# Row maxima beside attention: pieces of up to 1024 columns in one two-bank PSUM buffer in place of pieces of up to 512 in two one-bank buffers

## The chip, the core and the metric

The kernel runs on one core of a Trainium2 chip. The metric is the device time of one execution in microseconds (us), and the number to beat or lose to is the median of several executions of the kernel before. The engines are named as in the profile: PE (TensorE's matmuls; PEld are its weight loads), DVE (VectorE), ACT (ScalarE), POOL (GpSimd) and SP (SyncE, which only issues transfers here).

## What is computed

The reference is one block of a transformer: a modulated layer norm, causal attention with 16 query heads in 4 key/value groups, a residual, a second modulated layer norm and a soft mixture of experts. Only the attention matters here, for a batch of 2 and 2048 tokens:

```python
attn = jnp.einsum('bikgd,bjkd->bkgij', qg, k) * scale
attn = jnp.where(causal, attn, jnp.finfo(dt).min)
p = jax.nn.softmax(attn.astype(jnp.float32), axis=-1).astype(dt)
out = jnp.einsum('bkgij,bjkd->bikgd', p, v)
```

The softmax needs the maximum of every score row. The kernel finds all row maxima of a group of 4 heads before it attends that group.

## The kernel before

The program loops over the batch (`b`, twice), and inside it over the 4 key/value groups (`g`). For each group there is an attend stage, a loop over the 4 heads `h`. Attend stage `g` does two things at once: it computes exponentials and weighted values for group `g`, and it computes the score rows of group `g + 1` once more in the other orientation (rows of queries along the partitions) so that DVE can take their maxima. The last group of a batch has no next group, so only 3 of 4 attend stages carry maxima: 2 x 3 x 4 = 24 heads. The maxima of group 0 are taken in a stage of their own ahead of the first attend stage (line 981), in pieces of up to 1024 columns in four buffers of two PSUM banks each.

One head is a list written out by hand, the same on every engine, of `NS` = 22 steps, since there are `NU` = 20 units of scores (up to 1024 columns each) and the values run `LAG` = 2 steps behind. In step `k`:

- PE first computes the pieces of the next group's score rows that `WITH_STEP[k]` lists (line 1332, through `score_rows`, lines 1267 and 1270; the second is a mask product on the diagonal block), then the scores of unit `k + 2` (lines 1299 and 1302), then the values of unit `k - 2` (line 1319, up to 16 small products).
- ACT takes the exponential of unit `k` (line 630) and, at a few steps, copies finished outputs out of PSUM (line 619).
- The low part of the exponential is subtracted out either by POOL (line 499, 12 of the 20 units) or by DVE (line 956, the 8 units `k` = 1, 3, 6, 8, 11, 13, 16, 18; units 1 and 11 are 384 columns wide, unit 18 is 896, the others 1024).
- DVE, in step `k`, first does its subtraction if the unit is its own, and then the maxima of the pieces of that step (line 927, `take_maximum`). A short reciprocal (line 946) comes four times per head.

There are `NA` = 40 pieces per head, at most 512 columns wide. They use PSUM banks 6 and 7 in turn. DVE counts `a_max` up once for each piece it has reduced, with a start value of 2, so PE may write piece `m` once piece `m - 2` has been reduced; PE counts `a_ps` up for each finished piece. Banks 0 to 3 hold the scores and banks 4 and 5 the values, so there is no third bank for the maxima.

Of the kernel before, what the change touches and what calls it, by code (L numbers as in the profile page):

```python
# [19 lines left out]
AX = mybir.AxisListType  # L20

P = 128
B, T, D = 2, 2048, 512
H, HKV = 16, 4
DH = D // H
G = H // HKV
KT = D // P
NT = T // P
# [7 lines left out]
BANK = 512  # L36
# [30 lines left out]
UNITS = score_units()  # L67
NU = len(UNITS)
LAST = [max(k for k, u in enumerate(UNITS) if u[0] == j) for j in range(4)]
MAX_UNITS = [(i, p) for i in range(NT) for p in range(i // 4 + 1)]  # L70
NA = len(MAX_UNITS)

ON_POOL = [[(k % 5 in (0, 2, 4) if g < HKV - 1 else k % 4 == 1) for k in range(NU)] for g in range(HKV)]
# [19 lines left out]
def first_width(i, p):  # L93
    return min((i + 1) * P - p * 2 * BANK, 2 * BANK)
# [14 lines left out]
def program(nc, x, wq, bq, wk, bk, wv, bv, wo, gamma, beta, mu, scale, w1, b1, w2, b2, cond, wmod, cos_tab, sin_tab, out):  # L109
# [4 lines left out]
    with keep:  # L114
# [6 lines left out]
        ps = keep.enter_context(nc.psum_tensor("ps", [P, 8, BANK], F32))  # L121
# [19 lines left out]
        row_max = sb("row_max", [P, G, NT, 4], F32)  # L141
# [134 lines left out]
        a_ps, a_max, c_dve, c_ps, c_act, c_row = (sem(n) for n in ("a_ps", "a_max", "c_dve", "c_ps", "c_act", "c_row"))  # L276
# [454 lines left out]
        def _(dve):  # L731
# [22 lines left out]
            for b in range(B):  # L754
                for j in range(4):
                    m = b * 4 + j
# [62 lines left out]
            set_up = steps[0]  # L819


            dve.sem_inc(a_max, 2)
            dve.sem_inc(first_max, 4)
            dve.sem_inc(hp_done, 2)
            dve.sem_inc(t_lo, 2)
# [1 line left out]
            with dve.Fori(0, B) as b:  # L827
# [94 lines left out]
                def take_maximum(g, h, m):  # L922

                    i, p = MAX_UNITS[m]
                    w = min((i + 1) * P - p * BANK, BANK)
                    dve.wait_ge(a_ps, ((b * (HKV - 1) + g - 1) * G + h) * NA + m + 1)
                    dve.reduce_max(row_max[:, h, i, p:p + 1], ps[:, 6 + m % 2, 0:w], AX.X).then_inc(a_max, 1)  # L927

                def maxima_row(g):
                    u = b * HKV + g  # L930
                    if g == 0:
                        dve.wait_ge(first_max, (b + 1) * (G * NF) + 4)
                    else:
                        dve.wait_ge(a_max, (b * (HKV - 1) + g) * (G * NA) + 2)
                    dve.reduce_max(max_sb[:, :], row_max[:, :, :, :].rearrange("p h i a -> p (h i) a"), AX.X).then_inc(c_dve, 1)
                    dve.wait_ge(c_dve, 2 * u + 1)
                    dve.tensor_scalar(neg_max[:, :], max_sb[:, :], -1.0, None, ALU.mult).then_inc(c_dve, 1)
# [56 lines left out]
                with dve.Fori(0, NT // 2) as i:  # L994
                    for r in range(2):
                        n = b * NT + i * 2 + r
# [4 lines left out]
                    for r in range(2):  # L1001
                        n = b * NT + i * 2 + r
# [172 lines left out]
        def _(pe):  # L1175
# [4 lines left out]
            for j in range(2):  # L1180
                for kd in range(KT):
                    at = (j * KT + kd) * B
                    for k in range(KT):
                        mm = pe.matmul(ps[:, 0, at:at + B], wmod_sb[:, k, j * D + kd * P:j * D + (kd + 1) * P], c_s[:, k, :],
                                       start=(k == 0), stop=(k == KT - 1))
# [31 lines left out]
            with pe.Fori(0, B) as b:  # L1217
                with pe.Fori(0, NT // 2) as i:
                    for r in range(2):

                        n = b * NT + i * 2 + r
# [41 lines left out]
                def score_rows(g, h, i, p, bank):  # L1263

                    w = min((i + 1) * P - p * BANK, BANK)
                    diagonal = p == i // 4
                    mm = pe.matmul(ps[:, bank, 0:w], q_stack[0:SROWS, g % 2, h, i * P:(i + 1) * P], k_stack[0:SROWS, g % 2, p * BANK:p * BANK + w],  # L1267
                                   start=True, stop=not diagonal)
                    if diagonal:
                        mm = pe.matmul(ps[:, bank, w - P:w], identb[:, :], mask_qk[:, :], start=False, stop=True)  # L1270
                    return mm
# [6 lines left out]
                def attend(g):  # L1278

                    u = b * HKV + g  # L1280
                    pe.wait_ge(c_row, (u + 1) * 16)

                    pe.wait_ge(tr_done, (b * HKV + min(g + 2, HKV)) * NT + 2)

                    pe.wait_ge(ot_done, u * 4 + 1)
                    settle(pe)
                    with pe.Fori(0, G) as h:
                        n = u * G + h

                        def scores(k):  # L1290
                            j, tiles = UNITS[k]

                            pe.wait_ge(exp_done, n * NU + k + 1)
                            at = 0
                            for kt, q0 in tiles:
                                diagonal = kt >= 4 * j
                                bank, col = 2 * (k % 2) + at // BANK, at % BANK
                                at += QC - q0
                                mm = pe.matmul(ps[:, bank, col:col + QC - q0], k_stack[:, g % 2, kt * P:(kt + 1) * P],  # L1299
                                               q_stack[:, g % 2, h, j * QC + q0:(j + 1) * QC], start=True, stop=not diagonal)  # L1300
                                if diagonal:
                                    mm = pe.matmul(ps[:, bank, col:col + P], identb[:, :], mask_kq[:, :], start=False, stop=True)
                            mm.then_inc(s_ps, 1)

                        def values(k):
                            j, tiles = UNITS[k]
                            if k == 0 or UNITS[k - 1][0] != j:

                                pe.wait_ge(o_evac, n * 4 + j + 1)
                            if ON_POOL[g][k]:  # L1310
                                pe.wait_ge(lo_pool, pool_units(b, g, h, k) + 1)
                            else:
                                pe.wait_ge(lo_dve, dve_units(b, g, h, k) + 1)
                            at = 0
                            for kt, q0 in tiles:
                                for qt in range(q0 // P, 4):

                                    for part in (p_hi, p_lo):
                                        mm = pe.matmul(ps[:, 4 + j % 2, qt * VW:(qt + 1) * VW], part[:, k % 4, at:at + P], v_stack[:, g % 2, kt, :],  # L1319
                                                       start=(kt == 0 and qt == 0 and part is p_hi),  # L1320
                                                       stop=(kt == 4 * j + 3 and part is p_lo), skip_group_check=True)
                                    at += P
                            mm.then_inc(pv_done, 1)

                        scores(0)
                        scores(1)
                        for k in range(NS):
                            if g + 1 < HKV:
                                for m in WITH_STEP[k]:

                                    pe.wait_ge(a_max, ((b * (HKV - 1) + g) * G + h) * NA + m + 1)
                                    score_rows(g + 1, h, *MAX_UNITS[m], 6 + m % 2).then_inc(a_ps, 1)
                            if k + 2 < NU:
                                scores(k + 2)
                            if k >= LAG:
                                values(k - LAG)
# [31 lines left out]
                with pe.Fori(0, NT // 2) as i:  # L1368
                    for r in range(2):

                        n = b * NT + i * 2 + r
# [157 lines left out]
```

## Time and profile before

| what | value |
|---|---|
| runs (3), median | 3456.69 us |
| runs, lowest to highest | 3454.78 to 3458.37 us |
| profiled execution, its span from the first to the last instruction | 3459.2 us |
| profiled execution, its own time apart from the span | not listed; the span is taken for it, 2.5 us above the median of the runs |
| PE busy, share of the span | 2707.8 us, 78% |
| DVE busy, share of the span | 2182.2 us, 63% |
| ACT busy, share of the span | 1203.3 us, 35% |
| POOL busy, share of the span | 1113.3 us, 32% |
| mean granted TensorE clock | 0.860 |

A busy share is a mean over stages that have different limits, so it doesn't say what an attend stage waits for. The granted clock is given as a share of full speed: 1.00 is 2.4 GHz and 0.50 is 1.2 GHz. A matmul's duration in a row includes its way through the array, so two matmuls that follow each other overlap in the rows. A row of the timeline with "x4" merges four instructions of one kind, and its duration runs from the first start to the last end.

### The profile page before, as it was taken

To read this page: it belongs to the slowest core of one execution; us is meant where nothing else is said; L and a number is where in the kernel's file an instruction comes from. 1 tells how busy PE (TensorE), PEld (TensorE's weight loads), DVE (VectorE), ACT (ScalarE), POOL (GpSimd) and SP (SyncE) were. 2 spreads that over 40 slices of the span, in tenths; PEclk is the share of its full clock that TensorE was granted. 3 is DMA by queue.
4 is the path that set the end of the run, shared out by engine and by line. 5 is a ranking of instruction groups with operands and counts; after the bars stand their busy time and mean duration, and the time that the engine had idled before them with its cause. 6 is when DMAs were issued, how large, how long until landed. Compare 5 with 4: busy or idle time off the path is not lost.

```text
span 3459.2 us, 65407 instructions
## 1 busy us (share of the span) xinstructions
PE 2707.8 (78%) x21712; PEld 1546.5 (45%) x21712; DVE 2182.2 (63%) x3482; ACT 1203.3 (35%) x1764; POOL 1113.3 (32%) x887
## 2 busy tenths in 40 slices
PE   6377778777752999999947787777877179999898
PEld 3334455554521455534423355455554045554344
DVE  3898878888768333323549888887876843333244
ACT  1203545455613333322212254544554133333221
POOL 0003647465532000004620165564654200000265
PEclk9668889888985999978976698998988689999699
DMA  5100000000030111113430000000002001111243
GB/s 182 49 0 2 0 1 1 1 1 0 0 122 3 58 61 45 61 61 95 144 92 1 1 1 1 1 0 1 0 1 91 31 33 59 61 45 64 70 132 122
DMA packets 96719, 146.42 MB, mean 42 GB/s; under 512 B 28200, under 2 KB 53288, under 8 KB 94792
## 3 DMA queue, kind: packets, MB, share of 16 engines
q1 hardware_dynamic: 96296, 140.48, 12.2%
q10 hardware_dynamic: 288, 4.19, 0.3%
q8 instruction: 78, 1.28, 0.1%
q14 instruction: 57, 0.47, 0.0%
HBM read 90.00 MB, written 54.53 MB: 42 GB/s over the span
## 4 chain that ended last, share of the span: by engine, by line
PE 61%; DVE 18%; issue 11%; ACT 3%; DVEq 2%; DMA 2%; POOL 2%; ACTq 0%; POOLq 0%; SPq 0%
PE ps L1397 10%; PE ps L1420 10%; PE ps L1267 8%; PE ps L1299 5%; PE ps L1319 5%; DVE row_max L927 5%; PE ps L1498 4%; PE ps L1501 4%; PE ps L1499 3%; ACT p L630 2%; DVE row_max L981 2%; PE ps L1478 2%; PE ps L1477 2%; PE ps L1410 2%; DVE rot L885 1%
## 5 line engine op out<-in xcount | busy, mean ns | idle before, releaser
L630 ACT ACTIVATE p<-ps 128x1024 f32<-128x1024 f32 (+2 forms) x640 | 563.6, 896 | 380.0 <-PE ps L1319 331.6
L499 POOL TENSOR_TENSOR p_lo<-p 128x1024 f16<-128x1024 f32 (+2 forms) x328 | 579.3, 1775 | 306.1 <-ACT p L630 304.4
L927 DVE TENSOR_REDUCE row_max<-ps 128x512 f32 (+1 forms) x960 | 550.8, 605 | 121.0 <-PE ps L1270 80.6
L1267 PE MATMUL ps<-qk_t 96*128 96x512 f16 (+3 forms) x1280 | 465.9, 413 | 164.6 <-DVE row_max L927 126.5
L542 POOL TENSOR_TENSOR o_th<-o_th,mu_l 128x512 f32<-128x512 f32 x128 | 195.4, 1553 | 1035.2 <-DMA o_th<-logits_scratch 1035.2
L956 DVE TENSOR_TENSOR p_lo<-p 128x1024 f16<-128x1024 f32 (+2 forms) x312 | 425.3, 1376 | 80.2 <-ACT p L630 80.2
L1299 PE MATMUL ps<-qk_t 97*128 x1280 | 400.0, 387 | 62.0 <-ACT p L630 47.1
L1319 PE MATMUL ps<-v_stack,p 128*128 128x65 f16 x4352 | 373.9, 200 | 18.5 <-POOL p_lo L499 11.5
L1319 PE MATMUL ps<-v_stack,p_lo 128*128 128x65 f16 x4352 | 371.6, 199 | 0.0
L1319 PEld LDWEIGHTS ps<-v_stack,p 128*128 128x128 bf16 x4352 | 329.0, 102 | 84.9 <-POOL p_lo L499 20.2
L1319 PEld LDWEIGHTS ps<-v_stack,p_lo 128*128 128x128 f16 x4352 | 312.2, 102 | 43.8 <-issue 7.5
L1107 DVE TENSOR_TENSOR o_tl<-ps,o_tl 128x512 f16<-128x512 f32 x128 | 85.5, 689 | 380.8 <-ACT o_tl L684 380.8
L1420 PE MATMUL ps<-xln_h,o_tl 128*128 128x512 f16 x1024 | 320.2, 379 | 0.0
L1267 PEld LDWEIGHTS ps<-qk_t 96*128 x1280 | 126.3, 107 | 344.8 <-issue 158.8
L1168 DVE TENSOR_TENSOR o_tl<-o_th 128x512 f16<-128x512 f32 x128 | 170.1, 1333 | 123.4 <-ACT o_th L726 110.9
L475 POOL TENSOR_TENSOR rot<-qkv,cos 128x320 f32<-128x320 f32 x64 | 58.4, 913 | 577.5 <-DVE qkv L878 577.5
L1498 PE MATMUL ps<-xln_h,o_th 128*128 128x512 f16 x512 | 194.4, 380 | 17.0 <-DVE o_tl L1168 17.0
L1397 PE MATMUL ps<-xn_th,mu_h 128*128 128x512 f16 x512 | 197.2, 385 | 11.8 <-ACT o_th L679 7.6
L1397 PE MATMUL ps<-xn_tl,mu_h 128*128 128x512 f16 x512 | 197.1, 385 | 0.0
L1397 PE MATMUL ps<-xn_th,mu_l 128*128 128x512 f16 x512 | 197.1, 385 | 0.0
L1499 PE MATMUL ps<-xln_l,o_th 128*128 128x512 f16 x512 | 194.8, 381 | 0.0
L1420 PE MATMUL ps<-xln_l,o_tl 128*128 128x512 f16 x512 | 194.0, 379 | 0.0
(210 smaller groups left out, 4640.2 us busy)
## 6 DMA issues: line engine op xcount, KB each, us to landing
logits_scratch<-l_st SPq DMA_DIRECT2D x64, 512.0 KB, 3.4
o_th<-logits_scratch SPq DMA_DIRECT2D x128, 256.0 KB, 2.9
x_scratch<-xf SPq DMA_DIRECT2D x32, 256.0 KB, 2.0
w_sb<-in_L_ffn_W_dram SPq DMA_DIRECT2D x32, 256.0 KB, 2.7
o_th<-in_L_ffn_W_dram SPq DMA_DIRECT2D x32, 256.0 KB
mu_h<-x_scratch SPq DMA_DIRECT2D x8, 1024.0 KB, 7.8
out_dram<-mu_l SPq DMA_DIRECT2D x8, 1024.0 KB, 5.7
wmod_sb<-in_L_wmod_dram SPq DMA_DIRECT2D x4, 1536.0 KB, 11.5
```

The costliest lines, as they stand in the source:

```text
L499: pool.tensor_tensor(p_lo[:, k % 4, 0:w], p32[:, k % 4, 0:w], p_hi[:, k % 4, 0:w], ALU.subtract).then_inc(lo_pool, 1)
L542: pool.tensor_tensor(l_in[:, e % RING, :], l_in[:, e % RING, :], token_max[:, c * BANK:(c + 1) * BANK], ALU.subtract).then_inc(d_done, 1)
L630: act.activation(p32[:, k % 4, 0:w], scores_of(k, w), ACT.Exp, scale=SM_SCALE).then_inc(exp_done, 1)
L927: dve.reduce_max(row_max[:, h, i, p:p + 1], ps[:, 6 + m % 2, 0:w], AX.X).then_inc(a_max, 1)
L956: dve.tensor_tensor(p_lo[:, k % 4, 0:w], p32[:, k % 4, 0:w], p_hi[:, k % 4, 0:w], ALU.subtract).then_inc(lo_dve, 1)
L1267: mm = pe.matmul(ps[:, bank, 0:w], q_stack[0:SROWS, g % 2, h, i * P:(i + 1) * P], k_stack[0:SROWS, g % 2, p * BANK:p * BANK + w], start=Tr ...
L1299: mm = pe.matmul(ps[:, bank, col:col + QC - q0], k_stack[:, g % 2, kt * P:(kt + 1) * P], q_stack[:, g % 2, h, j * QC + q0:(j + 1) * QC], s ...
L1319: mm = pe.matmul(ps[:, 4 + j % 2, qt * VW:(qt + 1) * VW], part[:, k % 4, at:at + P], v_stack[:, g % 2, kt, :], start=(kt == 0 and qt == 0 ...
L1397: mm = pe.matmul(ps[:, q, :], left[:, k, bass.ts(t, S)], right[:, k, q * BANK:(q + 1) * BANK], start=(m == 0), stop=(m == 3 * KT - 1))
L1420: mm = pe.matmul(ps[:, 6, :], num_t[:, r, left, a, :], (xln_h, xln_l)[right][:, a, :], start=(a == 0 and left == right), stop=(a == NT - 1 ...
L1498: pe.matmul(ps[:, t % NB, :], c_hi[:, r, at], so_h[:, e, :], start=(e == 0), stop=False)
L1499: pe.matmul(ps[:, t % NB, :], c_hi[:, r, at], so_l[:, e, :], start=False, stop=False)
```

## The change

The list of pieces `MAX_UNITS` becomes that of the first stage: 24 pieces per head, up to 1024 columns wide. Banks 6 and 7 together are one buffer. PE writes a piece with one or two calls of `score_rows`, one for each bank, and counts `a_ps` up once; DVE reduces both banks with one instruction into `row_max[..., 2 * p]`. The start value of `a_max` falls from 2 to 1, so PE may write piece `m` once piece `m - 1` has been reduced. `WITH_STEP` is computed from `NA` as before and now lists one piece for each step, except for two pieces in step 10 and in step 21. The columns that are multiplied and reduced are the same.

```diff
-MAX_UNITS = [(i, p) for i in range(NT) for p in range(i // 4 + 1)]
+MAX_UNITS = [(i, p) for i in range(NT) for p in range(i // 8 + 1)]
 NA = len(MAX_UNITS)
...
-            dve.sem_inc(a_max, 2)
+            dve.sem_inc(a_max, 1)
...
                     i, p = MAX_UNITS[m]
-                    w = min((i + 1) * P - p * BANK, BANK)
+                    w = first_width(i, p)
                     dve.wait_ge(a_ps, ((b * (HKV - 1) + g - 1) * G + h) * NA + m + 1)
-                    dve.reduce_max(row_max[:, h, i, p:p + 1], ps[:, 6 + m % 2, 0:w], AX.X).then_inc(a_max, 1)
+                    dve.reduce_max(row_max[:, h, i, 2 * p:2 * p + 1],
+                                   ps[:, 6:8, :].rearrange("p a n -> p (a n)")[:, 0:w], AX.X).then_inc(a_max, 1)
...
-                        dve.wait_ge(a_max, (b * (HKV - 1) + g) * (G * NA) + 2)
+                        dve.wait_ge(a_max, (b * (HKV - 1) + g) * (G * NA) + 1)
...
                                     pe.wait_ge(a_max, ((b * (HKV - 1) + g) * G + h) * NA + m + 1)
-                                    score_rows(g + 1, h, *MAX_UNITS[m], 6 + m % 2).then_inc(a_ps, 1)
+                                    i, p = MAX_UNITS[m]
+                                    for a in range(-(-first_width(i, p) // BANK)):
+                                        mm = score_rows(g + 1, h, i, 2 * p + a, 6 + a)
+                                    mm.then_inc(a_ps, 1)
```

## Rows read from the trace of the kernel before

**Rows 1.** Groups of instructions, whole span: line, engine, count | busy us, mean ns | idle before

```profile
L927 DVE TENSOR_REDUCE row_max<-ps 128x512 f32 (+1 forms) x960 | 550.8, 605 | 121.0 <-PE ps L1270 80.6 <-PE ps L1267 34.2 <-issue 0.7
L1267 PE MATMUL ps<-qk_t 96*128 96x512 f16 (+3 forms) x1280 | 465.9, 413 | 164.6 <-DVE row_max L927 126.5 <-DVE row_max L981 25.2 <-ACT qk_t L603 2.6
```

**Rows 2.** Windows, one head each: length, busy PE, PEld, DVE, ACT, POOL; granted clock; DMA

```profile
345.06:385.42 40.36, 32.70 (x387) 20.73 (x386) 32.87 (x54) 20.21 (x25) 25.34 (x20) 0.87 0.00 0
...
543.73:580.83 37.10, 30.16 (x386) 19.09 (x385) 33.02 (x53) 18.93 (x24) 25.46 (x20) 0.95 0.00 0
...
2486.00:2525.30 39.30, 32.44 (x383) 20.53 (x380) 33.11 (x54) 18.94 (x25) 25.50 (x20) 0.87 0.00 0
```

**Rows 3.** Groups of instructions in the one head 543.7 to 580.8

```profile
L956 DVE TENSOR_TENSOR p_lo<-p 128x1024 f16<-128x1024 f32 (+2 forms) x8 | 10.9, 1368 | 0.6 <-ACT p L630 0.6
L946 DVE RECIPROCAL o_rec<-o_un 128x4 f32<-128x4 f32 x4 | 0.7, 169 | 0.0
```

**Rows 4.** Timeline of DVE in that head: start us, us, engine, line, count, idle before

```profile
553.80 0.56 DVE L927 TENSOR_REDUCE row_max<-ps 128x384 f32 x1 [0.50 <-PE ps L1270]
...
563.40 0.53 DVE L956 TENSOR_TENSOR p_lo<-p 128x384 f16<-128x384 f32 x1
...
565.81 1.94 DVE L956 TENSOR_TENSOR p_lo<-p 128x1024 f16<-128x1024 f32 x1
567.68 2.56 DVE L927 TENSOR_REDUCE row_max<-ps 128x512 f32 x4
...
571.52 1.22 DVE L956 TENSOR_TENSOR p_lo<-p 128x1024 f16<-128x1024 f32 x1
```

**Rows 5.** Timeline of PE in that head

```profile
553.44 0.22 PE L1270 MATMUL ps<-mask_qk,identb 128*128 128x128 bf16 x1
...
554.42 0.60 PE L1267 MATMUL ps<-qk_t 96*128 96x512 f16 x2
...
568.41 0.39 PE L1267 MATMUL ps<-qk_t 96*128 96x512 f16 x1 [1.37 <-DVE row_max L927]
569.01 0.39 PE L1267 MATMUL ps<-qk_t 96*128 96x512 f16 x1 [0.21 <-DVE row_max L927]
...
570.17 0.22 PE L1267 MATMUL ps<-qk_t 96*128 96x128 f16 x1
570.23 0.22 PE L1270 MATMUL ps<-mask_qk,identb 128*128 128x128 bf16 x1
```

**Rows 6.** The chain that ended last, part of that head: start us, us, what

```profile
551.25 0.70 DVE row_max L927
...
552.08 0.39 PE ps L1267
...
553.66 0.43 PE ps L1299 x2
554.09 0.48 PE ps L1319 x16
```

**Rows 7.** Groups on DVE in the first maxima stage, 191.5 to 271.5: by width, then together

```profile
L981 DVE TENSOR_REDUCE row_max<-ps 128x1024 f32 x40 | 47.9, 1215 | 0.0
L981 DVE TENSOR_REDUCE row_max<-ps 128x128 f32 x8 | 2.3, 282 | 3.3 <-PE ps L1270 3.3
...
L981 DVE TENSOR_REDUCE row_max<-ps 128x1024 f32 (+4 forms) x96 | 79.6, 905 | 3.4 <-PE ps L1270 3.3
```

**Rows 8.** Windows: first maxima stage, a head without maxima, two parts of the head

```profile
211.50:231.50 20.00, 16.57 (x56) 5.74 (x56) 20.00 (x26) 0.00 (x0) 0.00 (x0) 0.59 0.00 0
853.70:879.20 25.50, 21.03 (x244) 13.73 (x243) 15.17 (x14) 18.54 (x23) 9.87 (x8) 0.71 0.01 2
544.00:547.60 3.60, 1.86 (x14) 0.77 (x11) 2.60 (x4) 3.20 (x4) 3.35 (x4) 0.99 0.00 0
547.60:550.60 3.00, 2.95 (x24) 1.91 (x25) 2.47 (x4) 0.00 (x1) 1.32 (x1) 0.50 0.00 0
```

**Rows 9.** Timeline of PE in another head: two 512-column products at the lower clock

```profile
645.10 1.06 PE L1299 MATMUL ps<-qk_t 97*128 x2
```

## The prediction

> **What bounds the kernel now.** I read the groups of instructions of the whole span first. They show two engines that wait for each other: DVE's maxima take 550.8 us in 960 instructions and stand idle 121.0 us before them, nearly all of it for PE's score rows, while PE stands idle 164.6 us before those rows, 126.5 of it for the maxima [rows 1]. So I looked next at windows of one head each. In a head of 37.10 us DVE is busy 33.02, PE 30.16, POOL 25.46 and ACT 18.93 [rows 2]: DVE is the fullest engine, idle for only 4.08 us. ACT and POOL have slack. The timelines show how DVE stays so full. In the stretch from 565.81 it does a subtraction and then four maxima of 512 columns in one run without a gap [rows 4], because PE refills one bank (568.41, 569.01) while DVE still reads the other [rows 5]. The two banks are what hides PE's piece and both handovers behind DVE's work.
>
> **What the change removes.** DVE's maxima per head fall from 40 instructions of 605 ns mean [rows 1], 24.20 us, to 24. The widths of the 24 are exactly those of the first maxima stage, where they have a mean of 905 ns, 1024 columns taking 1215 ns and 128 taking 282 [rows 7]: 24 x 0.905 = 21.72 us. The change thus takes 2.48 us of instructions out of each head, 60 us over 24 heads. PE multiplies the same columns; 16 waits per head fall away and cost nothing measurable beside the next part.
>
> **What it adds.** Each piece now waits for the maximum just before it, and each maximum for the piece just before it. After a maximum ends, DVE gets its next piece only after: the signal to PE, 0.13 us (a maximum ends at 551.25 + 0.70 = 551.95, the matmul starts at 552.08 [rows 6]; where the weights are in place already it is 0.04, as 568.41 after the first of the maxima from 567.68 shows, so 0.04 to 0.13; I take 0.13, since a piece that waits must load its weights too); the piece itself, 0.60 us for two products of 512 columns and 0.28 for 128 columns with the mask product behind them, which adds 0.05 to 0.06, so 0.65 for 1024 columns with the mask [rows 5], the widths between on the line between these, 0.053 for each 128 columns; and the signal back, 0.14 us (the mask product ends at 553.44 + 0.22 = 553.66, the maximum starts at 553.80 [rows 4, 5]). For 1024 columns that is 0.87 us in which DVE has nothing to do, unless it has a subtraction to do in that step, which comes ahead of the maximum in its list and covers it.
>
> Only 8 of the 22 steps have one. I number the pieces of a head 0 to 23. Pieces 1, 3, 6, 8, 12, 14, 17 and 19 are covered; piece 0 lies at the change of heads; the 15 others (2, 4, 5, 7, 9, 10, 11, 13, 15, 16, 18, 20 to 23) stand bare. Their handovers cost 15 x 0.27 = 4.05 us. Their matmuls, in that order: 0.39, 0.49, 0.54, 0.65, 0.28, 0.60, 0.33, 0.39, 0.44, 0.60, 0.60, 0.60, 0.60, 0.60, 0.65, together 7.76. To these come 0.34 in step 11, where the subtraction has only 384 columns and lasts 0.53 [rows 4] against 0.87; 0.2 in step 9, whose piece of 128 columns comes round faster (0.83) than PE's own 0.11 + 0.43 + 0.48 for piece, scores and values [rows 6]; and 0.46 at the change of heads, where piece 0 must wait for piece 23's maximum: 0.55 less the end of the reciprocal. DVE's idle time becomes 4.05 + 7.76 + 0.34 + 0.2 + 0.46 = 12.8 us.
>
> DVE's work in a head: 21.72 for maxima, 10.9 for subtractions, 0.7 for reciprocals [rows 3], less some 1.4 where neighbours overlap (about 0.07 to 0.08 at a seam, as 565.81 + 1.94 against 567.68 [rows 4], at some 18 seams) = 31.9. The head comes to 31.9 + 12.8 = 44.7 us in place of 37.1, so 7.6 us more, and over 24 heads 182 us.
>
> What queues behind the waiting matmul on PE are the scores of unit k + 2 and the values of unit k - 2. They come later, but with the piece they need 0.43 + 0.43 + 0.48 = 1.34 us of a round of 0.87 + 1.215 = 2.09, so they fit while DVE reduces; and what waits for them, ACT's exponentials and POOL's subtractions, is less loaded per unit of time than before. DVE's own subtraction needs an exponential whose scores were issued two steps before, 2.9 us back at the most (piece, scores, values 1.4 with a handover of 0.3 and the exponential), while two rounds take 2.4 to 4.6: it stays covered. The attend stages without maxima, the first maxima stage and everything behind run the same instructions; I cost them at nothing.
>
> **The clock.** This is the one term that the rows leave open. Within the head the granted clock was 0.99 in the 3.6 us in which PE was busy for 1.86, and 0.50 in the 3.0 us that followed [rows 8]. In the first maxima stage, where PE only feeds DVE, it was 0.59; in one attend head without maxima 0.71 [rows 8]; in heads with maxima 0.95 with 37.10 us and 0.87 with 39.30 and 40.36 [rows 2]. After the change PE does the same work in a longer head, so it lies between these. A bare piece has some 0.35 us of columns that double at the lower clock (0.60 becomes 1.06 for 1024 [rows 5, 9]). If a head spent 30% of its time at the lower clock, that is 15 x 0.3 x 0.35 = 1.6 us; the heads before lose about 1.2 us in the mean by the same (38.3 against 37.1; 38.3 is the mean over the 18 heads that are not first in their stage, of which [rows 2] shows the first, one in the middle and the last). I add the difference, 0.4 us a head, 10 us in all, and bound it by 0.59 throughout: 82% of the time at the lower clock against 10% in the head at 0.95, 15 x 0.72 x 0.35 = 3.8 us a head, 91 us.
>
> **The sum.** 3459.2 + 182 + 10 = 3651 us against the profiled span; the median of the runs lies 2.5 us lower, so about 3649.
>
> **A rule on the other side, and one on mine.** Larger instructions serve a saturated DVE by [rows 2] and [rows 7]. The Trainium skill, "Perfetto Trace Analysis", section "Optimizing Scalar/DVE Operations", says so too: grouping into larger operations helps throughput where the engine is saturated, with about 125 ns of overhead per instruction on PSUM. By it, as an estimate, 16 x 24 x 0.125 = 48 us would be gained, in place of the 60 of the rows. Against it stands the section "Optimizing Tensor Performance" of the same page, which wants independent matmul groups to rotate through different PSUM banks so that the evacuation of one overlaps the next; here the rotation is what goes, and the run of four maxima without a gap is what it gave.
>
> **Rivals.**
> - Faster: DVE stays the bound and loses only its per-instruction cost. For it speaks 33.02 busy of 37.10. It would need PE's refill to stay hidden, and gives 3457 - 60 = 3397. It decides as long as the idle time added per head is below 2.5 us, that is below about 3 bare pieces of 0.8; I count 15. Chance 0.04.
> - No change: the idle time added balances the 2.5 us, because PE reaches the piece much earlier than I think. The wait on `a_max` forbids it. 3457, chance 0.03.
> - The clock falls as in the first maxima stage: 3649 + 81 = 3730 (91 in place of the 10). For it: PE idles in every round. Against it: at the lower clock PE's 1.34 us of columns become 2.7 and fill the round, so it isn't idle any more. Chance 0.15.
> - Slower, but less: DVE's subtractions vary from 1.22 to 1.94 us for the same 1024 columns [rows 4]. With POOL's spread over a longer head they may all come to 1.22; 384 columns took 0.53. That takes up to 2.6 us off a head, and handovers of 0.04 take 15 x 0.09 = 1.4 more: together 96 us, 3553 at the end, some 3600 for half of it. Chance 0.13.
>
> **How the numbers follow.** My forecast, bare pieces at about the clock of now, has 0.65, with its own range 3605 to 3695. The range of 3590 to 3730 leaves out the first two rivals (0.07), about half of the last (0.06) and the upper end of the clock's (0.05). The bound for no change is 0.2%, 6.9 us, about what a measurement of this kernel can tell. Slower 0.93, same 0.03, faster 0.04.
>
> **What would show it.** After the change line 927 should have 576 instructions of about 905 ns. Its idle time should rise from 121 us to about 330 (121 + 24 x 8.7, the 12.8 less the 4.1 of now), released by lines 1267 and 1270, with gaps of about 0.87 us before maxima of 1024 columns; where line 956 runs just ahead, there should be no gap. A head should take about 45 us with DVE busy for 32. PE's idle time before line 1267 that line 927 ends should rise to about 308 us (126.5 + 182). The first maxima stage and the attend stages without maxima should not move. I am wrong if DVE's runs keep touching, if heads are shorter than 42 us, or if the granted clock in them falls below 0.8.

## The result, and the profile after the change

The changed kernel took 3655.09 us (median of 4 runs, 3653.24 to 3656.02) against 3457.53 us for the kernel before (4 runs, 3454.78 to 3477.83). The ratio is 1.0563, with a 95% interval of 1.0535 to 1.0592: slower, 6 us above the forecast of 3649. The profiled execution has a span of 3651.3 us, which is 192.1 more than the 3459.2 of before; the forecast was 192 more.

The groups of instructions over the whole span, after, answer to [rows 1], and L957 and L982 to the subtractions and the first maxima (lines 956 and 981 before). Columns: count | busy us, mean ns | idle us just before them, and what ended it.

```profile
L927 DVE TENSOR_REDUCE row_max<-ps 128x1024 f32 (+4 forms) x576 | 524.8, 911 | 390.1 <-PE ps L1271 252.7 <-PE ps L1268 136.9
L1268 PE MATMUL ps<-qk_t 96*128 96x512 f16 (+3 forms) x1280 | 446.1, 433 | 295.3 <-DVE row_max L927 268.1 <-DVE row_max L982 21.3 <-ACT qk_t L603 2.6
...
L957 DVE TENSOR_TENSOR p_lo<-p 128x1024 f16<-128x1024 f32 (+2 forms) x312 | 389.1, 1259 | 71.5 <-ACT p L630 71.0
...
L982 DVE TENSOR_REDUCE row_max<-ps 128x1024 f32 (+2 forms) x192 | 159.1, 902 | 6.7 <-PE ps L1271 6.5
```

DVE's idle time before the maxima went from 121.0 to 390.1 us, 269.1 more, and PE's before the score rows that a maximum ends from 126.5 to 268.1. Each engine now stands while the other works. The whole account can be kept on DVE. Its subtractions stood like this in the same view of the kernel before:

```profile
L956 DVE TENSOR_TENSOR p_lo<-p 128x1024 f16<-128x1024 f32 (+2 forms) x312 | 425.3, 1376 | 80.2 <-ACT p L630 80.2
```

The maxima's busy time fell by 26.0 (550.8 to 524.8). The subtractions' fell by 36.2 and the idle time before them by 8.7. 269.1 - 26.0 - 36.2 - 8.7 = 198.2, of which 192.1 reach the span. The 192 first maxima outside the attend stages are where they were, at 159.1 us.

One more reading, of the maxima's row. The maxima before were 960 x 605 ns = 580.8 us laid end to end, but busy for only 550.8: 30 us were overlaps between neighbours that touched. After, 576 x 911 ns = 524.7 and the busy time is 524.8. No maximum follows another without a gap any more.

Windows of one head each, after, with the columns of [rows 2]: three of the 12 heads that are second or third in their stage, and the sum and means over the 12.

```profile
353.97:401.87 47.90, 35.48 (x386) 22.14 (x384) 30.86 (x37) 20.52 (x26) 25.01 (x20) 0.79 0.00 0
...
2403.31:2448.90 45.59, 33.75 (x386) 20.66 (x384) 30.38 (x38) 19.02 (x24) 25.25 (x20) 0.84 0.00 0
...
2628.88:2672.80 43.92, 31.18 (x388) 19.62 (x386) 30.13 (x37) 19.01 (x25) 25.27 (x20) 0.93 0.00 0
sum 555.84, PE 410.19 PEld 253.72 DVE 367.65 ACT 233.95 POOL 301.17; mean PE 34.18 PEld 21.14 DVE 30.64 ACT 19.50 POOL 25.10
```

A head takes 46.32 us in the mean (555.84 / 12), with DVE busy for 30.64 and so idle for 15.68, against the 4.08 of 37.10 in [rows 2] and 5.17 in the mean of the same 12 heads before. The three heads differ by 4 us. DVE's busy time hardly changes between them; what changes is the granted clock (0.79, 0.84, 0.93) and with it DVE's idle time (17.04, 15.21, 13.79).

The timeline of DVE in the head from 2403.31 shows the gaps (start us, us, instruction, [idle before it <- what ended it]).

```profile
2404.21 0.29 DVE L927 TENSOR_REDUCE row_max<-ps 128x128 f32 x1 [0.61 <-PE ps L1271]
2404.69 0.56 DVE L957 TENSOR_TENSOR p_lo<-p 128x384 f16<-128x384 f32 x1 [0.18 <-ACT p L630]
2405.91 0.43 DVE L927 TENSOR_REDUCE row_max<-ps 128x256 f32 x1 [0.67 <-PE ps L1271]
...
2409.64 0.68 DVE L927 TENSOR_REDUCE row_max<-ps 128x512 f32 x1
2411.10 0.82 DVE L927 TENSOR_REDUCE row_max<-ps 128x640 f32 x1 [0.79 <-PE ps L1271]
...
2417.95 1.21 DVE L957 TENSOR_TENSOR p_lo<-p 128x1024 f16<-128x1024 f32 x1
2419.08 1.22 DVE L927 TENSOR_REDUCE row_max<-ps 128x1024 f32 x1
...
2430.63 0.69 DVE L927 TENSOR_REDUCE row_max<-ps 128x512 f32 x1 [0.65 <-PE ps L1271]
2432.21 1.22 DVE L927 TENSOR_REDUCE row_max<-ps 128x1024 f32 x1 [0.89 <-PE ps L1268]
...
2445.19 1.23 DVE L927 TENSOR_REDUCE row_max<-ps 128x1024 f32 x1 [1.31 <-PE ps L1268]
2447.76 1.23 DVE L927 TENSOR_REDUCE row_max<-ps 128x1024 f32 x1 [1.34 <-PE ps L1271]
```

At 2432.21 a bare piece of 1024 columns costs DVE 0.89 us; the prediction had 0.87. At 2419.08 the same width costs nothing, since the subtraction of 1.21 us lay ahead of it while PE refilled the banks. At 2445.19 and 2447.76, where the granted clock is 0.50, bare pieces cost 1.31 and 1.34 us. Compare the run of four maxima without a gap in [rows 4].

### The profile page after: what moved, and what is told of

The parts are those of the page before. It is cut to its first block, busy times and chain, and to the rows that moved or that the text cites. A ratio compares the mean times of both kernels' runs of the same rounds, so it can differ in the third digit from the quotient of the medians.

```text
span 3651.3 us, 63871 instructions
## 1 busy us (share of the span) xinstructions
PE 2772.1 (76%) x21712; PEld 1573.7 (43%) x21712; DVE 2123.1 (58%) x3098; ACT 1205.1 (33%) x1764; POOL 1105.3 (30%) x887
## 4 chain that ended last, share of the span: by engine, by line
PE 56%; DVE 23%; issue 12%; ACT 3%; DVEq 2%; POOL 2%; DMA 2%; ACTq 0%; POOLq 0%; SPq 0%
PE ps L1401 9%; PE ps L1424 9%; DVE row_max L927 8%; PE ps L1268 8%; PE ps L1300 4%; PE ps L1320 3%; PE ps L1502 3%; PE ps L1505 3%; PE ps L1503 3%; DVE p_lo L957 3%; ACT p L630 2%; DVE row_max L982 2%; PE ps L1482 2%; PE ps L1481 2%; PE ps L1414 2%
## 5 line engine op out<-in xcount | busy, mean ns | idle before, releaser
L927 DVE TENSOR_REDUCE row_max<-ps 128x1024 f32 (+4 forms) x576 | 524.8, 911 | 390.1 <-PE ps L1271 252.7
L1268 PE MATMUL ps<-qk_t 96*128 96x512 f16 (+3 forms) x1280 | 446.1, 433 | 295.3 <-DVE row_max L927 268.1
L1300 PE MATMUL ps<-qk_t 97*128 x1280 | 439.6, 419 | 53.4 <-ACT p L630 40.7
L957 DVE TENSOR_TENSOR p_lo<-p 128x1024 f16<-128x1024 f32 (+2 forms) x312 | 389.1, 1259 | 71.5 <-ACT p L630 71.0
L1320 PE MATMUL ps<-v_stack,p 128*128 128x65 f16 x4352 | 393.9, 204 | 15.3 <-POOL p_lo L499 10.9
L1320 PE MATMUL ps<-v_stack,p_lo 128*128 128x65 f16 x4352 | 390.1, 203 | 0.0
L1320 PEld LDWEIGHTS ps<-v_stack,p 128*128 128x128 bf16 x4352 | 349.3, 105 | 89.3 <-issue 23.5
L1320 PEld LDWEIGHTS ps<-v_stack,p_lo 128*128 128x128 f16 x4352 | 331.7, 105 | 44.1 <-issue 9.5
L1268 PEld LDWEIGHTS ps<-qk_t 96*128 x1280 | 101.8, 109 | 459.1 <-issue 225.9
L1300 PEld LDWEIGHTS ps<-qk_t 97*128 97x128 f16 x1280 | 127.2, 113 | 164.6 <-issue 90.1
```

Of the source, the lines that this page charges most:

```text
L927: dve.reduce_max(row_max[:, h, i, 2 * p:2 * p + 1], ps[:, 6:8, :].rearrange("p a n -> p (a n)")[:, 0:w], AX.X).then_inc(a_max, 1)
L957: dve.tensor_tensor(p_lo[:, k % 4, 0:w], p32[:, k % 4, 0:w], p_hi[:, k % 4, 0:w], ALU.subtract).then_inc(lo_dve, 1)
```

## The experiments

The theory on trial: a wide maximum is as cheap as forecast, and what costs is the rotation. With one buffer PE's refill and DVE's reduction take turns. The rivals are the width itself, the lower granted clock, and the steps in which no subtraction covers the refill. Ratios are against the kernel before, run on the same chip in the same series; its medians there were 3458.89 to 3460.40 us. "After" is the changed kernel, 3655.09 us.

**One bank, narrow pieces (3 rounds).** The kernel before with its 40 pieces of up to 512 columns, all in bank 6. Rotation goes, width and count stay.

```diff
-            dve.sem_inc(a_max, 2)
+            dve.sem_inc(a_max, 1)
...
-  dve.reduce_max(row_max[:, h, i, p:p + 1], ps[:, 6 + m % 2, 0:w], AX.X).then_inc(a_max, 1)
+  dve.reduce_max(row_max[:, h, i, p:p + 1], ps[:, 6, 0:w], AX.X).then_inc(a_max, 1)
...
-  score_rows(g + 1, h, *MAX_UNITS[m], 6 + m % 2).then_inc(a_ps, 1)
+  score_rows(g + 1, h, *MAX_UNITS[m], 6).then_inc(a_ps, 1)
```

> The kernel before with its 40 pieces of up to 512 columns, but all of them in one PSUM bank: the rotation goes, the width stays. If the lost rotation is the cause, every piece that has no subtraction ahead of its maximum stands bare: 31 of 40 pieces at 0.27 us of handovers and 0.38 us of matmul in the mean, 20 us of idle DVE in a head of now 4, so about 54 to 56 us a head and 3820 to 3900 us in all, worse than the change itself. If the wider instructions are the cause (a maximum of 1.2 us holds up what is behind it), the time is that of the kernel before, 3440 to 3480 us.

Measured: 4106.96 us (4102.29 to 4113.2), ratio 1.1857 (1.1832 to 1.1881). The group of the maxima in this kernel, whole span:

```profile
L927 DVE TENSOR_REDUCE row_max<-ps 128x512 f32 (+1 forms) x960 | 586.5, 611 | 771.8 <-PE ps L1267 476.0 <-PE ps L1270 292.4
```

The mechanism holds and its size was set too low. Idle time before the maxima is 771.8 us, 650.8 more than in [rows 1], and the kernel is 647 slower than before in the same series (3460.40). Nothing is wider, so width is not needed for the loss. The timeline of DVE in one head shows the same exchange as in the changed kernel, with 40 gaps possible in place of 24:

```profile
624.79 0.69 DVE L927 TENSOR_REDUCE row_max<-ps 128x512 f32 x1 [0.89 <-PE ps L1267]
625.40 1.22 DVE L956 TENSOR_TENSOR p_lo<-p 128x1024 f16<-128x1024 f32 x1
626.74 0.29 DVE L927 TENSOR_REDUCE row_max<-ps 128x128 f32 x1
627.92 0.69 DVE L927 TENSOR_REDUCE row_max<-ps 128x512 f32 x1 [0.89 <-PE ps L1267]
```

A refill of 512 columns costs 0.89 us here. By the terms of the prediction (0.13 + 0.39 + 0.14) it would be 0.66. The product in the middle is what is longer, as the timeline of PE shows: 0.60 us in place of 0.39, in a microsecond whose granted clock is 0.50.

```profile
627.17 0.60 PE L1267 MATMUL ps<-qk_t 96*128 96x512 f16 x1 [0.58 <-DVE row_max L927]
```

**A third bank, and its control (3 rounds).** To free bank 5, the products with the values are put into bank 4 alone; that by itself is the control. Then the 40 narrow pieces rotate over banks 5, 6 and 7.

```diff
-  mm = pe.matmul(ps[:, 4 + j % 2, qt * VW:(qt + 1) * VW]
+  mm = pe.matmul(ps[:, 4, qt * VW:(qt + 1) * VW]
-            act.sem_inc(o_evac, 2)
+            act.sem_inc(o_evac, 1)
... (this much is the control; the next lines are added to it)
+def max_bank(m):
+    return 6 if m == NA - 1 else 5 + m % 3
...
-            dve.sem_inc(a_max, 2)
+            dve.sem_inc(a_max, 3)
-  pe.wait_ge(a_max, ((b * (HKV - 1) + g) * G + h) * NA + m + 1)
-  score_rows(g + 1, h, *MAX_UNITS[m], 6 + m % 2).then_inc(a_ps, 1)
+  pe.wait_ge(a_max, ((b * (HKV - 1) + g) * G + h) * NA + m + 1 + (m in (1, NA - 1)))
+  score_rows(g + 1, h, *MAX_UNITS[m], max_bank(m)).then_inc(a_ps, 1)
```

> Control for the next run: the kernel before with the values of all four column blocks of a head in one PSUM bank in place of two in turn, so the next block's values wait until ACT has copied the last one out. The maxima keep their two banks. Four such waits in each of 32 heads, between nothing (hidden under DVE, which sets the pace of a head) and about 1 us each: 3457 to 3585 us, 3480 expected.

Measured: 3461.52 us (3453.97 to 3468.55), ratio 1.0008 (0.9996 to 1.0021). The values' second bank is worth nothing that can be measured.

> The control with the bank that came free given to the maxima: pieces of up to 512 columns in three banks in turn. If the number of buffers is what the time hangs on, the third still gains a little on the control, since DVE idles 4 us a head and PE waits for a maximum 5.9 us: 0.5 to 1.5 us a head, 12 to 36 us less than the control. If two banks already hide all that can be hidden, the same as the control within 10 us.

Measured: 3401.29 us (3396.5 to 3404.0), ratio 0.9831 (0.9815 to 0.9847): 60 us below the control, 1.7 times the upper end of what was expected, and 1.7% faster than the kernel before. The group of the maxima, whole span:

```profile
L932 DVE TENSOR_REDUCE row_max<-ps 128x512 f32 (+1 forms) x960 | 529.0, 599 | 72.3 <-PE ps L1275 63.2 <-PE ps L1272 4.3 <-issue 0.4
```

One head of it as a window, and a run of maxima in that head:

```profile
528.86:563.20 34.34, 27.26 (x390) 18.15 (x387) 32.59 (x54) 18.81 (x25) 26.58 (x21) 1.00 0.00 0
```

```profile
530.80 4.88 DVE L932 TENSOR_REDUCE row_max<-ps 128x512 f32 x8
```

Against the kernel before, idle time fell from 121.0 to 72.3 us and the busy time of the same 960 instructions from 550.8 to 529.0, as more of them touch: eight in a row here, four in [rows 4]. The head is 34.34 us long with DVE busy for 32.59, so 95% full. With 512-column pieces the number of rotating banks thus gives 4107 us for one, 3458 for two and 3401 for three.

**Wide pieces with part of the rotation (3 rounds).** The 24 wide pieces of the changed kernel over banks 5, 6 and 7: pieces above 512 columns are halved over banks 5 and 6, then 7 and 6, and so on. The outer bank is filled while DVE still reduces the piece before; only the middle one waits. The values stay in bank 4, as in the control, and DVE takes the maxima of both halves with one instruction. The lines below are against the changed kernel; those of the values' bank and of DVE's instruction are left out.

```diff
+PAIRS = ((5, 6), (7, 6))
...
-            dve.sem_inc(a_max, 1)
+            dve.sem_inc(a_max, 2)
...
-  for a in range(-(-first_width(i, p) // BANK)):
-      mm = score_rows(g + 1, h, i, 2 * p + a, 6 + a)
-  mm.then_inc(a_ps, 1)
+  w, at = first_width(i, p), 2 * p * BANK
+  part = w if w <= BANK else w // 2
+  for a in range(w // part):
+      if a:
+          pe.wait_ge(a_max, ((b * (HKV - 1) + g) * G + h) * NA + m + 2)
+      mm = score_part(g + 1, h, i, at + a * part, part, PAIRS[m % 2][a])
+  mm.then_inc(a_ps, 1)
```

> The changed kernel's 24 pieces of up to 1024 columns, but over three banks (the values in one bank, as in the control): a piece above 512 columns is halved over an outer bank and the middle one, even pieces outer bank 5, odd pieces outer bank 7. PE may fill the outer bank while DVE still reduces the piece before; only the half in the middle bank waits for it. So half the rotation comes back at the full width. If the lost rotation is the cost, the five bare pieces of up to 512 columns are filled ahead (0.55 to 0.71 us each) and the ten bare wide ones save about 0.2 us each: 5.2 us a head, 125 us, 3500 to 3560 us. If wide maxima cost by themselves, the time stays near the changed kernel's, 3640 to 3670 us.

Measured: 3501.14 us (3497.93 to 3506.29), ratio 1.0121 (1.0094 to 1.0147). The maxima now have two lines, L933 above 512 columns and L930 up to 512 (the row names only one form of it):

```profile
L933 DVE TENSOR_REDUCE row_max<-ps 128x1024 f32 (+3 forms) x384 | 430.6, 1121 | 154.3 <-PE ps L1284 80.0 <-PE ps L1281 72.8
...
L930 DVE TENSOR_REDUCE row_max<-ps 128x128 f32 x192 | 92.9, 484 | 56.6 <-PE ps L1284 56.2
```

And the timeline of DVE in one head:

```profile
577.10 0.68 DVE L930 TENSOR_REDUCE row_max<-ps 128x512 f32 x1
578.36 1.23 DVE L933 TENSOR_REDUCE row_max<-ps 128x1024 f32 x1 [0.59 <-PE ps L1281]
579.50 1.22 DVE L962 TENSOR_TENSOR p_lo<-p 128x1024 f16<-128x1024 f32 x1
580.65 0.81 DVE L933 TENSOR_REDUCE row_max<-ps 128x640 f32 x1
```

And that of PE, with the two halves of the piece that DVE reduces at 578.36 in one row:

```profile
577.31 0.90 PE L1281 MATMUL ps<-qk_t 96*128 96x512 f16 x2
```

Idle time before the maxima is 154.3 + 56.6 = 210.9 us, 179 less than in the changed kernel, and the time is 154 less, with the same 576 reductions at the same widths. That settles the main question: most of the loss comes back when half of each piece can be filled ahead. The gap that stays, 0.59 us before 1024 columns, is the half that can't: PE's row begins 0.47 us before the maximum from 577.10 ends and ends 0.15 before the next begins. With the same three banks, though, narrow pieces take 3401 us and these 3501. Three banks are three narrow buffers but only one and a half wide ones, which fits the difference; nothing else was tried on it.

**The subtractions split, to cover more steps (3 rounds).** In the changed kernel, DVE's subtractions of 896 and 1024 columns are cut in two: 512 columns in their own step, the rest ahead of the next step's maximum.

```diff
+  if in_two(k - 1):
+      low_part(k - 1, BANK, width(UNITS[k - 1][1])).then_inc(lo_dve, 1)
   if k < NU and not ON_POOL[g][k]:
       dve.wait_ge(exp_done, n * NU + k + 3)
-      dve.tensor_tensor(p_lo[:, k % 4, 0:w], p32[:, k % 4, 0:w], p_hi[:, k % 4, 0:w], ALU.subtract).then_inc(lo_dve, 1)
+      if in_two(k):
+          low_part(k, 0, BANK)
+      else:
+          low_part(k, 0, width(UNITS[k][1])).then_inc(lo_dve, 1)
```

> The changed kernel with DVE's six subtractions of 896 and 1024 columns per head done in two parts, the first 512 columns in their own step, the rest ahead of the maximum of the next step. Nothing else moves. If bare pieces are the cost, a part of about 0.68 us covers most of the 0.87 us of a refill in twice as many steps: about 0.5 us saved for each split subtraction, less about 0.12 us for the second instruction, so 2.2 us a head and 53 us in all, 3585 to 3625 us. If the cost lies elsewhere (width of the maxima, PE's clock), the six extra instructions a head only add: 3655 to 3680 us.

Measured: 3724.99 us (3716.99 to 3729.42), ratio 1.0751 (1.0726 to 1.0775): 70 us slower than after, where 30 to 70 less had been expected. A clear miss, and the two groups of DVE show of what kind:

```profile
L927 DVE TENSOR_REDUCE row_max<-ps 128x1024 f32 (+4 forms) x576 | 524.6, 911 | 335.1 <-PE ps L1279 201.7 <-PE ps L1276 131.6
L954 DVE TENSOR_TENSOR p_lo<-p 128x512 f16<-128x512 f32 (+3 forms) x456 | 517.1, 1142 | 72.4 <-ACT p L630 71.8
```

The covering did work: idle time before the maxima fell by 55.0 us, about what was hoped. But the subtractions' busy time rose from 389.1 to 517.1, by 128.0. 128.0 - 55.0 = 73, near the 70 measured. Some 20 of the 128 are the cut itself, as 144 times two instructions of 0.68 us stand in place of one of 1.22 (a sixth of them are a little narrower). Why the rest came can be read from the timelines of POOL and of DVE in one head.

```profile
2522.02 1.89 POOL L499 TENSOR_TENSOR p_lo<-p 128x1024 f16<-128x1024 f32 x1 [2.87 <-ACT p L630]
...
2543.18 1.89 POOL L499 TENSOR_TENSOR p_lo<-p 128x1024 f16<-128x1024 f32 x1 [1.71 <-ACT p L630]
...
2546.47 0.82 POOL L499 TENSOR_TENSOR p_lo<-p 128x384 f16<-128x384 f32 x1
```

```profile
2520.91 0.68 DVE L954 TENSOR_TENSOR p_lo<-p 128x512 f16<-128x512 f32 x1
2522.98 1.47 DVE L954 TENSOR_TENSOR p_lo<-p 128x512 f16<-128x512 f32 x1
...
2543.96 1.66 DVE L954 TENSOR_TENSOR p_lo<-p 128x512 f16<-128x512 f32 x1
2546.68 1.17 DVE L954 TENSOR_TENSOR p_lo<-p 128x512 f16<-128x512 f32 x1
```

A half takes 0.68 us when POOL is not subtracting. When it starts inside one of POOL's subtractions, it ends 0.54 to 0.56 us after that one ends: POOL ends at 2523.91, 2545.07 and 2547.29, and DVE's halves end at 2524.45, 2545.62 and 2547.85. So DVE's work does not run at a reduced rate meanwhile; it waits for POOL's whole instruction and then does its 512 columns. Cutting an instruction in two lets it be caught twice: of the 264 halves of 512 columns in the 24 heads, 167 begin inside one of POOL's subtractions and take 1.38 us in the mean, and the other 97 take 0.68. The Trainium skill, "SBUF — State Buffer", section "Who interferes with whom", states that a DVE instruction with two SBUF inputs contends with a GpSimd instruction that reads SBUF, and that what they contend for is held as an exclusive lock. The three ends above agree with it.

**Extra products on PE, in the kernel after and in the kernel before (3 and 5 rounds).** To raise the granted clock without touching the maxima, PE multiplies 248 columns into a corner of a values' bank that nobody reads; no part of the computation changes. In the first form there are 5 and 8 of these products in a head's first two steps and, in the changed kernel alone, 4 after most later steps; PE also waits, at the start of a head, until ACT has copied out the outputs of the head before. In the second form, in the changed kernel, there are 4 in nine chosen steps, none at the head's start, and no such wait.

```diff
+  def filler(count, fresh):
+      j = UNITS[max(k - LAG, 0)][0]
+      for _ in range(count):
+          pe.matmul(ps[:, 4 + j % 2, 260:508], identh[:, :], w_h[:, 0].rearrange("p g n -> p (g n)")[:, 0:248],
+                    start=fresh, stop=fresh, skip_group_check=True)
...
+  if g + 1 < HKV and k == 0:   # ahead of the pieces of step 0
+      pe.wait_ge(o_evac, n * 4 + 1)
...
+  if g + 1 < HKV and k == 0:
+      filler(5, True)
...
+  if g + 1 < HKV and k == 1:
+      filler(8, True)
+  if g + 1 < HKV and k >= LAG and k - LAG not in LAST:   # not in the kernel before
+      filler(4, False)
... (second form, in place of all these)
+  if g + 1 < HKV and k in (6, 8, 11, 15, 16, 17, 18, 19, 20):
+      filler(4)
```

> The changed kernel with extra products on PE whose results nobody reads, in unused columns of the values' banks: 5 and 8 of 248 columns at the head's first two steps and 4 at the end of most later steps, in heads with maxima only. It tests how much of the loss is PE's lower clock. In the changed kernel a head takes 44.05 us at a granted clock of 0.93 and 47.91 at 0.78; if the clock is a part of the loss, the filler brings the clock above 0.93 and the heads to 43 or 44 us, 60 to 80 us less in all, 3575 to 3595 us, although PE does 7 to 8 us of columns more per head. If the clock doesn't matter, the extra work is hidden in PE's waits or costs up to 30 us: 3650 to 3690 us.

Measured: 3639.89 us (3635.97 to 3645.34), ratio 1.0515 (1.0492 to 1.0538), 15 us less than after, above the one theory's range and under the other's.

> The kernel before with the same filler at the first two steps of a head alone, where PE waits and the clock then falls to 0.50 for 3 us. If the filler holds the clock, heads of 38.3 us in the mean come to about 37: 20 to 35 us less, 3422 to 3437 us. If it only delays PE, 3457 to 3480 us.

Measured: 3456.57 us (3442.13 to 3459.58), ratio 0.9973 (0.9959 to 0.9988): 4 to 9 us gained, where 20 or more had been expected. The clock did rise: over the 18 heads that are not first in their stage its mean went from 0.92 to 0.96, and their mean length from 38.35 to 37.99 us. So little came of it that the clock's price in the kernel before stays open. That its refills lie behind DVE's work would explain it, but in [rows 2] DVE's idle time is 7.49 and 6.19 us in the heads at 0.87 against 4.08 at 0.95; and the 13 products and the wait have a price of their own, which was not measured apart.

> The changed kernel with the filler only in nine steps in which PE waits long for a wide maximum, and none at the start of a head, since the first filler also delayed the pieces after short maxima. If the lower clock costs 1 to 2 us a head, 3605 to 3630 us; if the clock is no part of it, 3650 to 3665 us.

Measured: 3620.56 us (3616.92 to 3623.41), ratio 1.0464 (1.0437 to 1.049), 34.5 us less than after, as expected. The same 12 heads of each filled kernel, sum and means, first form and then second:

```profile
sum 552.16, PE 452.42 PEld 301.16 DVE 364.78 ACT 232.98 POOL 305.06; mean PE 37.70 PEld 25.10 DVE 30.40 ACT 19.41 POOL 25.42
```

```profile
2335.67:2380.33 44.66, 35.90 (x424) 22.31 (x422) 30.51 (x36) 19.04 (x24) 24.94 (x20) 0.91 0.00 0
...
2598.14:2642.09 43.95, 35.00 (x423) 21.85 (x421) 30.14 (x37) 18.94 (x25) 25.25 (x20) 0.93 0.00 0
sum 538.52, PE 424.91 PEld 264.20 DVE 367.93 ACT 233.73 POOL 302.85; mean PE 35.41 PEld 22.02 DVE 30.66 ACT 19.48 POOL 25.24
```

With the windows of the changed kernel these give the clock's price. Over its 12 heads, DVE's idle time goes from a mean of 16.7 us (five heads at 0.79) over 14.9 (four at 0.87 and 0.88) to 13.8 (one at 0.93). A straight line through the 12 falls by 20.4 us per unit of granted clock and reaches 12.4 at full clock; without the four heads that lie in the first stage of a batch, where ACT has more to do, it falls by 16.9 and reaches 12.8. The second form raised the mean clock of the heads from 0.838 to 0.918. The line then gives 14.1 us of idle time; (538.52 - 367.93) / 12 = 14.2 was measured. So the relation between heads is also what an intervention finds. The first form came to 0.956, where the line gives 13.3, but had (552.16 - 364.78) / 12 = 15.6, so 2.3 us a head of the 2.4 won were taken back. About 0.7 us of its excess over the second form lies before a head's first three pieces, where the wait and the 13 products are, and 0.6 before the next 17, where the products stand in the way of the pieces: before piece 10, for one, DVE waits 1.41 us in the first form and 0.99 in the second, both at a granted clock of 1.00.

**One more subtraction to POOL, in the three-bank kernel (3 rounds).** DVE was 95% full there, so unit 1's subtraction of each head is given to POOL.

```diff
-  k % 5 in (0, 2, 4) if
+  k % 5 in (0, 2, 4) or k == 1 if
```

> The three banks, and unit 1's subtraction (384 columns) moved from DVE to POOL in the heads with maxima. With three banks DVE is busy 32.6 us of a head of 34.3, so if DVE alone sets the pace now, its 1.9 us for that unit come off: 1.3 to 1.9 us a head, 3355 to 3370 us. If PE or POOL set the pace, 3395 to 3420 us.

Measured: 3424.83 us (3421.72 to 3427.31), ratio 0.9898 (0.9873 to 0.9923), about 23 us slower than without, and outside both ranges that had been expected. The groups of DVE:

```profile
L932 DVE TENSOR_REDUCE row_max<-ps 128x512 f32 (+1 forms) x960 | 534.3, 602 | 134.2 <-PE ps L1275 114.2 <-PE ps L1272 12.3
...
L961 DVE TENSOR_TENSOR p_lo<-p 128x1024 f16<-128x1024 f32 (+2 forms) x288 | 401.2, 1405 | 73.5 <-ACT p L635 72.0
```

The idle time before the maxima rose by 61.9 us, from 72.3 to 134.2, though the banks are the same. The subtractions lost 24.7 us of busy time and 21.7 of idle time before them, from 425.9 and 95.2 in the three-bank kernel, and that didn't make up for it. A subtraction on DVE is also the time in which PE refills the banks, as seen at 2417.95 above, and here one of them is gone. That reading fits but was not taken apart from the longer chain of subtractions on POOL, so it stays open.

## Why the prediction was right, and where its steps missed

- **The mechanism** (a bare piece leaves DVE with nothing to do, for a handover, the products and a handover): shown. The gap of 0.89 us against 0.87 stands in the trace, pieces behind a subtraction of 1024 columns have no gap except near the start of a head, one bank alone loses 647 us with nothing widened, and a partial rotation gives back 154 of the 198.
- **The instructions.** 576 maxima at 911 ns against 905. The saving of 60 us was counted as durations laid end to end, where 580.8 - 524.7 = 56 came out. As busy time it is only 26.0, since 30 us of the old durations lay over each other; the prediction took its seams off DVE's sum, in another place. By the Trainium skill, "Perfetto Trace Analysis", section "Optimizing Scalar/DVE Operations", 48 us were estimated; 56 agree with its direction. The gain was there, and the engine was no longer saturated.
- **Idle time at full clock, 12.8 us a head.** The lines through the heads reach 12.4 to 12.8 there, though no head of the changed kernel lies above 0.93. Right as a total; for the single gaps see the next two points.
- **The clock, 1.6 us a head in all and 0.4 more than before.** This term was mis-sized. From 12.4 to the mean of 15.68 it is 3.3 us a head. The share of time was right: a mean clock of 0.838 out of the levels 1.2 and 2.4 GHz is 32% at the lower, where 30% had been assumed. The price of one wide piece was right too: 1.31 us at 2445.19 against 0.89 at 2432.21 is 0.42 more, and 0.60 to 1.06 for its products had been taken, 0.46 more. What failed is that the lower clock was spread evenly over the 15 bare pieces. In the head from 2403.31 it lies at the two ends, as the windows of its start, middle and end show:

```profile
2403.40:2407.20 3.80, 3.45 (x15) 1.42 (x14) 1.48 (x5) 2.82 (x4) 3.28 (x4) 0.50 0.00 0
2407.20:2438.40 31.20, 23.19 (x320) 15.31 (x318) 23.26 (x28) 15.77 (x20) 21.27 (x17) 0.97 0.00 0
2438.40:2448.90 10.50, 7.02 (x55) 3.85 (x52) 5.56 (x7) 0.39 (x1) 0.70 (x1) 0.56 0.00 0
```

  The idle time before pieces 0 to 2 of this head is 2.35 us where the prediction's terms give 1.12, before pieces 20 to 23 it is 4.94 against 3.53, and before the 17 others 7.92 against 8.16. Over the 12 heads the excess is 1.3, 0.6 and 0.9 us. The prediction called itself wrong if the clock in the heads fell below 0.8: in 5 of 12 heads it was 0.79, and the mean was 0.838. Of its rival with the first stage's clock (3.8 us a head against the 0.4) a part came true.
- **What queues on PE was said to fit while DVE reduces.** That holds for rounds of 1024 columns and fails at the start of a head, where the maxima are short. Piece 1 was counted as covered, and in the 12 heads DVE stands idle 0.84 us in the mean between the maxima of pieces 0 and 1. In the head from 2403.31 these are the 0.18 and 0.67 at 2404.69 and 2405.91, and the timeline of PE shows why:

```profile
2404.41 1.03 PE L1300 MATMUL ps<-qk_t 97*128 x2 [0.35 <-ACT p L630]
2405.24 0.42 PE L1268 MATMUL ps<-qk_t 96*128 96x256 f16 x1
```

  The maximum of piece 0 ends at 2404.21 + 0.29 = 2404.50, but piece 1 starts only at 2405.24, behind the scores of a unit, which take 1.03 us at a granted clock of 0.50. The prediction had allowed 0.2 us for this, in step 9 alone.
- **DVE's busy time, 31.9 us a head.** 30.64 was measured. The prediction kept the 10.9 us of subtractions, though it listed their shrinking as a rival. It came true in part: their mean fell from 1376 to 1259 ns and their busy time by 36.2 us. Of the 192 in the 24 heads, 72 began inside one of POOL's before and 57 after, and their durations fell by 32.0 us in all, 1.3 a head. The timelines of the split kernel show what such a meeting costs.
- **The sum.** These misses lie in opposite directions, 15.68 - 12.8 = +2.9 of idle time against -1.3 of busy time. The head is 46.32 us where 44.7 had been worked out for full clock. But before also lost to the clock: the same 12 heads took 38.22 us there, and 37.1 in the head chosen. So the difference, 8.1 us a head, is near what was forecast (7.6 + 0.4). From the first maximum of a stage to its last, the six stages with maxima took 201.5 us more (907.3 before, 1108.8 after), 8.4 a head, and 9.4 came off outside these stretches, where nothing had been forecast. That the total fits to 6 us owes something to luck: the misses cancel.
- **What was to be shown.** Idle time before line 927: 390.1 us against "about 330", for the reasons just given. PE's idle time ended by line 927: 268.1 against 308; PE's work itself took longer (2772.1 us busy over the span, 2707.8 before), which fits the lower clock. The first maxima did not move. The first attend stage without maxima was to stay and took 121.3 us against 118.7, at a granted clock of 0.81 against 0.90; a change of that stage's clock had been costed at nothing.

The rule of the Trainium skill that spoke against the change, "Perfetto Trace Analysis", section "Optimizing Tensor Performance" (independent groups of matmuls should rotate through different banks, so that one's evacuation overlaps the next), is what the runs bear out: 4107, 3458 and 3401 us for one, two and three banks.

## What to carry to other kernels

Before merging two small buffers into one large one, count the pieces that have other work of the consumer between them: each piece without such cover then costs the producer's whole time and both handovers. Count as cover only what lasts longer than everything that the producer has queued ahead of the piece. The saving per instruction (here 56 us in all) is paid for by 269 us of waiting. Where banks can be found, spend them on more narrow buffers before wider ones, and when a second engine can lock out the first, cutting instructions in two can cost more than it covers (128 us against 55 here).

## What the runs showed of the hardware that had not been expected

- Subtractions on DVE and on POOL exclude each other by whole instructions: 0.68 us alone for 512 columns, 1.17 to 1.66 in the rows above when POOL had begun first, ending 0.54 to 0.56 us after POOL's. It holds the other way round too: in the changed kernel, POOL's subtractions of 1024 columns take 1.89 us alone, and the 89 that begin inside one of DVE's end 1.75 us after it (median).
- The granted clock differs between heads of one execution that do the same products (0.79 to 0.93 in the changed kernel), and DVE's idle time follows it by about 2 us for each 0.1. Within the head shown it is 0.50 at the start with PE busy for 3.45 of 3.80 us, and 0.97 in the middle.
- Extra products on PE that nobody reads made the changed kernel 34.5 us faster, when they stood in nine chosen steps of a head; spread over most steps they gave 15.
